# Old-state part of y in 128-row column tiles, with each head's state widened by zeros, and a new order of the steps

## The chip, the cores and the metric

The kernel runs on all 8 cores of one Trainium2 chip, each on one of the 8 sequences of the batch. No core talks to another. The time is device microseconds of the slowest core.

## The reference

For one sequence x (512 tokens by 512 features, f32), with 16 heads of 32, chunks of 128 tokens:

```
xn = layernorm(x)
q, k, v = split(xn @ w_qkv.T);  q, k -> [q cos, q sin], [k cos, k sin]      (64 per head)
for each chunk, for each head:
    scores = (q k^T) * diag_decay
    o      = scores v + (q * q_decay) state
    state  = block_decay * state + (k * k_decay)^T v
s = o @ w_proj.T
g = silu( (gelu(xn @ w_gating[0]) * (xn @ w_gating[1])) @ w_linear )         (inputs rounded to fp8 e4m3)
out = x + s * g
```

The change touches the second term of o, (q * q_decay) state.

## The kernel before, in words

The features of q, k and v are worked in four groups of 128 rows (G = 4), each with 4 heads of 32 rows (HG = 4, E = 32). Tokens are four chunks of 128 (C = 4, CH = 128). Each engine has its own list of steps, written out by hand in the table ORDER and read by `steps(engine)`; a step is a kind and a number, and engines meet through counting semaphores alone. A step of TensorE ("pe") is one of these:

- `xt` transposes a tile of xn; `qa`, `q`, `k`, `v` are the projections (q and k by group of 128 rows, v by chunk); `warm` and `spread` are small helpers at the start.
- `ffn.n` is one of 16 pieces of the gate and up products (8 matmuls of 512 columns, into gate_ps and up_ps, L741). ScalarE copies them out (`gate`, `up`) and does the gelu; VectorE multiplies, casts and rounds them (`mul`, `cast`, `act`).
- `kt.n` transposes rotated k of group n; `score.n` makes the scores of group n for 4 heads in 32-row by 128-column tiles (L764); VectorE multiplies by the decay (`st.n`, L606).
- `kv.n` makes the three chunks' new state terms in y_ps, in tiles of 128 rows by 32 columns (L776); `state.n` on VectorE runs the recurrence over the chunks and leaves three states of both parts (cos and sin) in `state`, 128 rows by 32 (L618, L621).
- `y.n` makes the output of group n in y_ps (512 tokens). `new_part` multiplies the values of a chunk by the decayed scores, 128 rows by 32 columns for each head (L788); `old_part` multiplies the state by q_dec (q times q_decay, step `qdec`), head by head, in tiles of 32 rows by 32 columns at the diagonal (L796). ScalarE copies y out (`yv.n`).
- `most` and `rest` are the output projection (L833), `lin.0` to `lin.3` the ffn's second product (L821).

Weights of the ffn come in 24 pieces of 512 KB through a ring of 5 (`load`, SyncE's queue); each is scaled (`scale`, on ScalarE or VectorE) and rounded (`round`, VectorE, L470), and `ffn.n` waits for a count of rounded pieces. The weights of q, k and v are split into a high and a low f16 half (`w_high` L411 and L557, `w_low` L511); w_low.8 to w_low.11 are those of v, and `v.0` waits for all four. `top`, `pair`, `diag`, `spread` and `w_scale` find the largest weight for the scale. `reduce`, `clamp`, `abs` and `table` make the sines and cosines, and `rotq` and `rotk` (L577) rotate q and k. `rstd` is done on GpSimd (L337, L339), `norm` on VectorE (L455).

y_ps is one bank shared by the k, kv and y steps; `wait_y_bank` waits for whoever reads the step before in that bank. `st` and `q_dec` have one buffer each, so st.n and qdec.n wait until y.(n-1) is done. The state has two buffers.

Of the kernel before, what the change touches and what calls it, by code (L numbers as in the profile page):

```python
# [69 lines left out]

ORDER = {
    "pe": """
        warm.0 warm.1 xt.0 xt.1 warm.2 xt.2 qa.0 xt.3 ffn.0 k.0 spread.0 ffn.1 q.0 ffn.2 q.1 spread.1 ffn.3 q.2
        spread.2 ffn.4 k.1 ffn.5 v.0 v.1 v.2 v.3 ffn.6 kt.0 k.2 score.0 ffn.7 kv.0 kt.1 ffn.8 kv.1 score.1 ffn.9
        y.0 ffn.10 k.3 kt.2 ffn.11 kv.2 score.2 ffn.12 y.1 ffn.13 q.3 kt.3 ffn.14 score.3 y.2 ffn.15 kv.3 most.0
        y.3 most.1 rest.0 rest.1 most.2 lin.0 lin.1 lin.2 lin.3 rest.2 most.3 rest.3
    """,
    "act": """
        angle.0 angle.1 turn.0 angle.2 angle.3 turn.1 xh.0 xf.0 xf.1 xh.1 xf.2 xh.2 x8.0 x8.1 x8.2 x8.3 xf.3
        abs.0 table.0 up.0 abs.1 gate.0 xh.3 scale.2 table.1 w_high.1 up.1 gate.1 scale.4 w_high.2 w_high.3 up.2  # L80
        gate.2 scale.3 gelu.0 gelu.1 gelu.2 gate.3 up.3 gelu.3 scale.5 w_high.5 w_high.6 w_high.7 w_high.8
        w_high.10 up.4 gate.4 gelu.4 scale.6 turn.2 turn.3 up.5 gate.5 vtok.0 gelu.5 abs.2 table.2 vtok.1 abs.3
        table.3 vtok.2 vtok.3 up.6 k_tok.0 gate.6 gelu.6 up.7 gate.7 gelu.7 k_tok.1 gate.8 gelu.8 up.8 scale.100
        gate.9 scale.13 up.9 gelu.9 yv.0 up.10 gate.10 gelu.10 scale.14 k_tok.2 gate.11 gelu.11 up.11 gate.12
        gelu.12 up.12 scale.104 yv.1 gate.13 gelu.13 up.13 k_tok.3 gate.14 gelu.14 up.14 yv.2 up.15 gate.15
        gelu.15 yv.3 ffnev.0 tanh.0 ffnev.1 tanh.1 ffnev.2 tanh.2 ffnev.3 tanh.3
    """,
    "dve": """
        bn.0 aggr.0 bn.1 aggr.1 norm.0 bn.2 aggr.2 norm.1 reduce.0 norm.2 bn.3 aggr.3 scale.0 round.0 norm.3
        clamp.0 xl.0 reduce.1 clamp.1 xl.1 xl.2 top.0 top.1 scale.1 pair.0 diag.0 round.1 rotk.0 w_scale.0  # L90
        w_scale.1 w_scale.2 w_scale.3 round.2 top.2 w_low.1 xl.3 rotq.0 w_low.2 top.3 pair.1 diag.1 round.3
        round.4 rotq.1 w_scale.4 w_scale.5 top.4 top.5 pair.2 diag.2 w_scale.6 w_scale.7 round.5 w_scale.8
        w_scale.9 w_scale.10 w_low.5 w_scale.11 old_back.0 w_high.9 w_low.8 w_low.9 w_high.11 w_low.10 w_low.11
        rotk.1 reduce.2 reduce.3 clamp.2 v_dec.0 w_low.3 scale.7 round.6 round.7 scale.9 clamp.3 w_low.6 w_low.7
        v_dec.1 rotq.2 v_dec.2 scale.8 round.8 round.9 scale.10 round.10 mul.0 cast.0 act.0 mul.1 mul.2 cast.1
        cast.2 rotk.2 act.1 act.2 mul.3 st.0 scale.11 state.0 round.11 cast.3 act.3 mul.4 mul.5 cast.4 act.4
        cast.5 act.5 scale.12 round.12 mul.6 cast.6 act.6 state.1 mul.7 mul.8 cast.7 cast.8 act.7 act.8
        scale.101 round.13 st.1 mul.9 cast.9 scale.102 mul.10 cast.10 round.14 rotk.3 act.9 act.10 scale.15
        state.2 round.15 mul.11 cast.11 act.11 round.100 round.101 round.102 scale.103 round.103 mul.12
        scale.105 round.104 round.105 cast.12 act.12 st.2 mul.13 scale.107 rotq.3 scale.106 round.106 round.107  # L100
        qdec.2 cast.13 act.13 mul.14 cast.14 act.14 st.3 state.3 qdec.3 mul.15 cast.15 act.15 gated.0 out.0
        gated.1 out.1 gated.2 out.2 gated.3 out.3
    """,
    "pool": """
        rstd.0 rstd.1 rstd.2 rstd.3 qdec.0 qdec.1
    """,
    "sp": """
        xload.0 xload.1 xload.2 w.0 xload.3 load.0 w.6 w.2 w.1 load.1 load.2 load.3 load.4 w.3 w.4 w.5 small.0
        load.5 load.6 load.7 decay.0 load.8 load.9 w_proj.0 load.10 load.11 load.12 load.13 load.14 load.15
        load.100 load.101 load.102 load.103 load.104 load.105 load.106 load.107 store.0 store.1 store.2 store.3  # L110
    """,
# [18 lines left out]
def build(nc, x, w_qkv, w_proj, w_gating, w_linear, ident_th_d, decay_d, dec_d, out):  # L130
    ctx = ExitStack()
    with ctx:
# [3 lines left out]
        def sem(name):  # L136
# [7 lines left out]
        decay = sb("decay", [P, HEADS, CH], F32)  # L144
        trig = sb("trig", [P, G, 2, T], F32)
        ident_th = sb("ident_th", [P, P + G], F32)
        dec = sb("dec", [P, G * CH + HEADS + G], F32)
        wmax = sb("wmax", [P, 3, 2], F32)
        wpair = sb("wpair", [P, 3], F32)
        wall = sb("wall", [P, 3], F32)  # L150
# [33 lines left out]
        ident, th = ident_th[:, 0:P], ident_th[:, P:P + G]  # L184
        qdec = dec[:, 0:G * CH].rearrange("p (g i) -> p g i", g=G)
        kdec, bdec = dec[:, G * CH:G * CH + HEADS], dec[:, G * CH + HEADS:G * CH + HEADS + G]
        w_stage = [flat8[:, 0:KB * DIM], flat8[:, KB * DIM:2 * KB * DIM], yT[:, :, :].rearrange("p a b -> p (a b)")]
        wdiag = k_tok[:, :, :, :].rearrange("p a b d -> p (a b d)")[:, 0:3 * P].rearrange("p (n k) -> p n k", n=3)
        res = xn
# [137 lines left out]
        def _(pool):  # L327
# [6 lines left out]
            for kind, n in steps("pool"):  # L334
                if kind == "rstd":
                    pool.wait_ge(ln_aggr, n + 1)
                    nc.gpsimd.tensor_scalar(var_eps[:, n:n + 1], mv[:, n, 1:2], EPS, None, ALU.add).then_inc(ln_var, 1)  # L337
                    pool.wait_ge(ln_var, n + 1)
                    nc.gpsimd.tensor_tensor(rstd[:, n:n + 1], var_eps[:, n:n + 1], expo[:, :], ALU.pow).then_inc(ln_rstd, 1)  # L339
                if kind == "qdec":  # L340
                    if n == 0:
                        pool.wait_ge(small_in, 16)
                    pool.wait_ge(q_ready, n + 1)
                    if n >= 1:

# [107 lines left out]
        def _(dve):  # L453
# [61 lines left out]
            for kind, n in steps("dve"):  # L515
# [65 lines left out]
                if kind == "v_dec":  # L581
                    if n == 0:
# [27 lines left out]
                if kind == "state":  # L610
                    dve.wait_ge(kv_done, n + 1)
                    if n >= 2:

                        dve.wait_ge(y_done, n - 1)
                    for c in range(C - 1):
                        new, old = (state[:, n % 2, i, :, :].rearrange("p a e -> p (a e)") for i in (c, max(c - 1, 0)))
                        if c == 0:
# [31 lines left out]
        def _(pe):  # L649
# [16 lines left out]
            for kind, n in steps("pe"):  # L666
# [111 lines left out]
                    ins.then_inc(kv_done, 1)  # L778
                if kind == "y":
                    pe.wait_ge(st_ready, n + 1)  # L780
                    pe.wait_ge(state_ready, (C - 1) * (n + 1))
                    pe.wait_ge(qdec_ready, n + 1)
                    wait_y_bank(kind, n)

                    def new_part(c, first):
                        for h in range(HG):
                            rows = slice(h * E, (h + 1) * E)
                            ins = nc.tensor.matmul(y_ps[rows, c * CH:(c + 1) * CH], v_tok[:, c, n * P + h * E:n * P + (h + 1) * E],  # L788
                                                   st[:, h, c, :], start=first, stop=c == 0 or not first)
                        return ins  # L790

                    def old_part(c, first):
                        for part in range(2):
                            for h in range(HG):
                                rows = slice(h * E, (h + 1) * E)
                                ins = nc.tensor.matmul(y_ps[rows, c * CH:(c + 1) * CH], state[rows, n % 2, c - 1, part, :],  # L796
                                                       q_dec[rows, part, c - 1, :], start=first and part == 0,
                                                       stop=not first and part == 1, tile_position=(h * E, h * E))
                        return ins

                    new_part(0, True)
                    new_part(1, True)
                    old_part(1, False)
                    old_part(2, True)
                    new_part(2, False)
                    new_part(3, True)
                    ins = old_part(3, False)
                    ins.then_inc(y_done, 1)
                if kind == "lin":
                    if n == 0:  # L810
# [28 lines left out]
def constants():  # L839
# [8 lines left out]
    sg = s.reshape(G, HG).T[head]  # L848
    qdec = np.exp(-sg[:, :, None] * (idx + 1.0)[None, None, :]).astype(np.float32)
    bdec = np.exp(-sg * CH).astype(np.float32)  # L850
    return {"decay": decay, "dec": np.concatenate([qdec.reshape(P, G * CH), kdec, bdec], axis=1)}


def laid_out(L0_attn_w_qkv, L0_attn_w_proj, L0_attn_theta, L0_ffn_w_gating, L0_ffn_w_linear):
# [25 lines left out]
```

## Time and profile before

| | us |
|---|---|
| median of 3 runs (136.72 to 138.51) | 137.17 |
| the profiled execution | 135.57 |
| its span, slowest core (core 2) | 133.8 |
| spans of the eight cores | 131.4 to 133.8 |

The time of an execution is the slowest core's span with 1.8 us around it (135.57 against 133.8). The span goes from the first to the last instruction. Matmuls overlap in the records: the start of the next one is a better measure of one than its own duration. The granted clock of TensorE was 0.993 to 1.000 on all cores, which is its level of 2.4 GHz.

### The profile page before, as it was taken

How to read it: one execution, taken by the hardware profiler on the slowest of the kernel's cores; microseconds unless marked ns; L12 is line 12 of the kernel's file. 1: busy time of each engine (PE TensorE's matmuls, PEld its weight loads, DVE VectorE, ACT ScalarE, POOL GpSimd, SP SyncE). 2: the span in 40 equal slices, each digit the busy share in tenths (PEclk: the TensorE clock that was granted, in tenths of full speed). 3: DMA queues.
4: the chain of work that ended last, by engine and by line, in shares of the span. 5: the costliest groups of instructions: out<-in, count | busy, mean ns of one | idle time of the engine just before them, and what ended most of it. 6: DMA issues, size and time to landing. Idle time of an engine off the chain costs nothing.

```text
span 133.8 us, 2983 instructions; the slowest of 8 cores (131.4 to 133.8 us)
## 1 busy us (share of the span) xinstructions
PE 125.2 (94%) x1212; PEld 66.2 (49%) x1212; DVE 96.1 (72%) x194; ACT 79.4 (59%) x127; POOL 9.1 (7%) x17
## 2 busy tenths in 40 slices
PE   6998989999999999999999949999999999999970
PEld 2366526454444445756664645557645444444420
DVE  0598999999999999999979893979393000255252
ACT  4599999999999976738577706636150200333300
POOL 2264000041000000000022000000000000000000
PEclk9999999999999999999999999999999999999998
DMA  3999999999998232744431457800000000022022
GB/s 83 238 334 386 398 244 163 331 413 332 331 318 290 32 137 69 250 162 157 143 110 65 156 143 205 256 37 5 5 0 5 0 0 0 0 78 78 0 78 78
DMA packets 6204, 20.44 MB, mean 153 GB/s; under 512 B 688, under 2 KB 816, under 8 KB 5936
## 3 DMA queue, kind: packets, MB, share of 16 engines
q1 hardware_dynamic: 6048, 20.20, 47.6%
q8 instruction: 9, 0.15, 0.5%
q10 hardware_dynamic: 144, 0.07, 0.2%
q14 instruction: 3, 0.02, 0.1%
HBM read 19.21 MB, written 1.05 MB: 151 GB/s over the span
## 4 chain that ended last, share of the span: by engine, by line
PE 65%; ACT 16%; DVE 9%; issue 3%; DMA 3%; DVEq 0%; ACTq 0%
PE s_ps L833 11%; PE s_ps L726 8%; PE gate_ps L741 8%; PE up_ps L741 7%; PE y_ps L714 6%; PE job_ps L821 5%; PE y_ps L796 5%; PE y_ps L788 3%; DMA ident_th<-in_ident_th 3%; PE s_ps L764 3%; PE up_ps L821 3%; PE gate_ps L821 3%; ACT wg L371 2%; PE s_ps L754 2%; PE job_ps L714 2%
## 5 line engine op out<-in xcount | busy, mean ns | idle before, releaser
L741 PE MATMUL gate_ps<-x,wg 128*128 128x512 fp8e4 (+1 forms) x68 | 16.7, 367 | 2.0 <-DVE wl L470 1.7
L741 PE MATMUL up_ps<-x,wg 128*128 128x512 fp8e4 x64 | 16.4, 379 | 0.0
L636 DVE SCALAR_TENSOR_TENSOR trig<-trig 128x512 bf16<-128x512 bf16 x4 | 2.8, 691 | 17.4 <-ACT trig L449 17.4
L833 PE MATMUL s_ps<-wpT,yT 128*128 128x512 f32 x32 | 14.4, 598 | 0.1
L440 ACT ACTIVATE act<-up_ps 128x512 bf16<-128x512 f32 x16 | 9.4, 585 | 6.2 <-PE up_ps L741 6.2
L440 ACT ACTIVATE gate<-gate_ps 128x512 bf16<-128x512 f32 x16 | 9.5, 592 | 6.0 <-PE gate_ps L741 5.5
L606 DVE TENSOR_TENSOR st<-s_ps,decay 128x2048 f32<-128x2048 f32 x4 | 9.2, 2289 | 2.7 <-PE y_ps L796 2.6
L407 ACT ACTIVATE gate<-gate 128x512 bf16<-128x512 bf16 x16 | 9.8, 626 | 0.3
L741 PEld LDWEIGHTS up_ps<-x,wg 128*128 128x128 f16 x64 | 6.3, 98 | 7.3
L741 PEld LDWEIGHTS gate_ps<-x,wg 128*128 128x128 f16 x68 | 5.9, 97 | 7.9 <-DVE wl L470 1.9
L833 PEld LDWEIGHTS s_ps<-wpT,yT 128*128 128x128 f32 x32 | 5.9, 190 | 6.8 <-issue 6.6
L446 ACT ACTIVATE trig<-job_ps 128x512 bf16<-128x512 f32 x2 | 1.2, 597 | 12.0 <-PE job_ps L821 12.0
L764 PE MATMUL s_ps<-q_rot,k_rot 32*128 32x128 f32 x256 | 8.3, 276 | 0.0
L627 DVE TENSOR_TENSOR act<-gate,act 128x512 bf16<-128x512 bf16 x16 | 6.4, 418 | 2.4 <-ACT act L440 2.2
L764 PEld LDWEIGHTS s_ps<-q_rot,k_rot 32*128 32x128 f32 x256 | 7.5, 186 | 0.9 <-issue 0.8
L371 ACT ACTIVATE wg<-ring 128x1024 f16<-128x1024 f32 x7 | 7.4, 1054 | 0.3 <-PE up_ps L741 0.3
L428 ACT ACTIVATE yT<-y_ps,old_back 128x512 f32<-128x512 f32 x3 | 2.1, 687 | 9.2 <-PE y_ps L796 9.2
L347 POOL TENSOR_TENSOR q_dec<-q_rot,dec 128x768 f32<-128x768 f32 x2 | 3.6, 1810 | 55.0 <-PE y_ps L796 38.8
L821 PE MATMUL job_ps<-wl,act 128*128 128x512 f16 x32 | 7.2, 379 | 0.0
L653 PE MATMUL gate_ps<-st 128*128 128x512 bf16 x14 | 5.9, 612 | 1.2 <-DVE st L458 1.2
L796 PE MATMUL y_ps<-q_dec,state 32*32 32x128 f32 x192 | 6.9, 272 | 0.0
L470 DVE TENSOR_SCALAR wg<-wg 128x1024 int16<-128x1024 int16 x16 | 6.5, 422 | 0.5
(109 smaller groups left out, 249.1 us busy)
## 6 DMA issues: line engine op xcount, KB each, us to landing
ring<-in_w_gating SPq DMA_DIRECT2D x16, 512.0 KB, 10.4
ring<-in_w_linear SPq DMA_DIRECT2D x8, 512.0 KB, 4.1
wl<-in_w_qkv SPq DMA_DIRECT2D x3, 512.0 KB, 9.2
xin<-in_x SPq DMA_DIRECT2D x4, 256.0 KB, 4.6
yT<-in_w_qkv SPq DMA_DIRECT2D x2, 512.0 KB, 18.1
decay<-in_decay SPq DMA_DIRECT2D x1, 1024.0 KB, 15.1
wpT<-in_w_proj SPq DMA_DIRECT2D x1, 1024.0 KB, 13.3
out<-xn SPq DMA_DIRECT2D x4, 256.0 KB, 2.0
```

What stands on the lines that cost most here:

```text
L371: nc.scalar.activation(piece_of(n), ring[:, slot, :], ACT.Copy, scale=F8).then_inc(act_scaled, 1)
L407: nc.scalar.activation(gate[:, n % GU_RING, :], gate[:, n % GU_RING, :], ACT.Gelu_apprx_tanh).then_inc(gelu_ready, 1)
L440: nc.scalar.activation(slot, ps[:, :], ACT.Copy, scale=1.0 / F8).then_inc(ready, 1)
L470: return nc.vector.tensor_scalar(bits, bits, RND16, RND16, ALU.add, ALU.subtract)
L606: nc.vector.tensor_tensor(st[:, :, :, :], s_ps[:, :, :].rearrange("p h (c i) -> p h c i", c=C), decay[:, n * HG:(n + 1) * HG, :].rearrange ...
L714: ins = nc.tensor.matmul(ps[:, toks], w[:, kb, :], xx[:, kb, toks], start=kb == 0 and m == 0, stop=kb == KB - 1 and m == len(parts) - 1)
L726: ins = nc.tensor.matmul(s_ps[:, n, :], xx[:, kb, toks], w[:, kb, cols], start=kb == 0 and m == 0, stop=kb == KB - 1 and m == 2)
L741: ins = nc.tensor.matmul(ps[:, c * CH:(c + size) * CH], wg8[:, n % W8_RING, i, kb, :], x8[:, c:c + size, kb, :], start=kb == 0, stop=kb == ...
L764: ins = nc.tensor.matmul(s_ps[:, h, toks], k_rot[rows, n, part, toks], q_rot[rows, n, part, toks], start=part == 0, stop=part == 1, tile_p ...
L796: ins = nc.tensor.matmul(y_ps[rows, c * CH:(c + 1) * CH], state[rows, n % 2, c - 1, part, :], q_dec[rows, part, c - 1, :], start=first and ...
L821: ins = nc.tensor.matmul(lin_ps[n][:, :], act8[:, k, n * P:(n + 1) * P], wl8[:, k, :], start=k == 0, stop=k == HT - 1)
L833: ins = nc.tensor.matmul(bank_part, yT[:, kb, n * P:(n + 1) * P], wpT[:, kb, cols], start=kb == 0, stop=kb == KB - 1)
```

## The change

The old-state part of y no longer uses 32 by 32 tiles. For each group a `wide` tensor is made of the state: for each of the 6 (chunk, part) pairs and each head, all 128 rows of the state times a 0/1 mask `own` that keeps only that head's 32 rows. A matmul of it with all 128 rows of q_dec gives the same sums, since the other heads' rows meet zeros. Its weights are 128 rows by 32 columns, as those of the new-token part. The y step goes chunk by chunk: new part, then both old parts. The multiply is a new step `pad.n` of 128 by 768 elements on GpSimd. `wide` has no memory of its own: for group 0 it lies in yT, for group g in k_rot of group g - 1, so pad.n waits for those to be used up. The state's buffer is now freed by `wide_ready` instead of `y_done`. The constant `dec` grows by 4 columns (the mask). The order of all steps is new; qdec.0 and qdec.2 are on VectorE, qdec.1 and qdec.3 on GpSimd (before: 0 and 1 on GpSimd, 2 and 3 on VectorE).

```diff
     "pool": """
-        rstd.0 rstd.1 rstd.2 rstd.3 qdec.0 qdec.1
+        rstd.0 rstd.1 rstd.2 rstd.3 pad.0 qdec.1 pad.1 pad.2 pad.3 qdec.3
...
+        own = dec[:, G * CH + HEADS + G:G * CH + HEADS + G + HG]
+        wide_size = (C - 1) * 2 * HG * E
+        wide = [(yT[:, 2:4, :].rearrange("p g t -> p (g t)") if g == 0 else
+                 k_rot[:, g - 1, :, :].rearrange("p a t -> p (a t)"))[:, 0:wide_size].rearrange(
+                     "p (n h e) -> p n h e", n=2 * (C - 1), h=HG) for g in range(G)]
...
+                if kind == "pad":
+                    pool.wait_ge(state_ready, (C - 1) * (n + 1))
+                    if n == 0:
+                        pool.wait_ge(small_in, 16)
+                        pool.wait_ge(wl_ready[V], G)
+                    else:
+                        pool.wait_ge(scores_done, n)
+                        pool.wait_ge(wide_ready, n)
+                    nc.gpsimd.tensor_tensor(
+                        wide[n], state[:, n % 2, :, :, :].rearrange("p c a e -> p (c a) e").rearrange("p n (h e) -> p n h e", h=1
+                                                                    ).to_broadcast([P, 2 * (C - 1), HG, E]),
+                        own.rearrange("p (n h e) -> p n h e", n=1, e=1).to_broadcast([P, 2 * (C - 1), HG, E]),
+                        ALU.mult).then_inc(wide_ready, 1)
...
                 if kind == "state":
                     dve.wait_ge(kv_done, n + 1)
                     if n >= 2:
-                        dve.wait_ge(y_done, n - 1)
+                        dve.wait_ge(wide_ready, n - 1)
...
                 if kind == "y":
                     pe.wait_ge(st_ready, n + 1)
-                    pe.wait_ge(state_ready, (C - 1) * (n + 1))
+                    pe.wait_ge(wide_ready, n + 1)
                     pe.wait_ge(qdec_ready, n + 1)
                     wait_y_bank(kind, n)
-                    def new_part(c, first):
+                    for c in range(C):
                         for h in range(HG):
                             rows = slice(h * E, (h + 1) * E)
                             ins = nc.tensor.matmul(y_ps[rows, c * CH:(c + 1) * CH], v_tok[:, c, n * P + h * E:n * P + (h + 1) * E],
-                                                   st[:, h, c, :], start=first, stop=c == 0 or not first)
-                        return ins
-                    def old_part(c, first):
-                        for part in range(2):
-                            for h in range(HG):
-                                rows = slice(h * E, (h + 1) * E)
-                                ins = nc.tensor.matmul(y_ps[rows, c * CH:(c + 1) * CH], state[rows, n % 2, c - 1, part, :],
-                                                       q_dec[rows, part, c - 1, :], start=first and part == 0,
-                                                       stop=not first and part == 1, tile_position=(h * E, h * E))
-                        return ins
-                    new_part(0, True)
-                    new_part(1, True)
-                    old_part(1, False)
-                    old_part(2, True)
-                    new_part(2, False)
-                    new_part(3, True)
-                    ins = old_part(3, False)
+                                                   st[:, h, c, :], start=True, stop=c == 0)
+                        if c >= 1:
+                            for part in range(2):
+                                for h in range(HG):
+                                    rows = slice(h * E, (h + 1) * E)
+                                    ins = nc.tensor.matmul(y_ps[rows, c * CH:(c + 1) * CH], wide[n][:, 2 * (c - 1) + part, h, :],
+                                                           q_dec[:, part, c - 1, :], start=False, stop=part == 1)
                     ins.then_inc(y_done, 1)
```

TensorE at the start, from qa.0 on, before (L690 is qa, L672 is xt.3, L741 ffn, L714 of y_ps is k.0, of job_ps q.0, L685 spread):

```order
L690 MATMUL job_ps<-k_rot,wl 128x256 x4
L672 MATMUL s_ps<-ident_th,xn 128x128 x4
L741 MATMUL gate_ps<-x,wg 128x256 x8
L741 MATMUL up_ps<-x,wg 128x512 x4
L714 MATMUL y_ps<-k_rot,wl 128x512 x4
L685 MATMUL s_ps<-k_tok,st 128x128
L741 MATMUL gate_ps<-x,wg 128x512 x4
L741 MATMUL up_ps<-x,wg 128x512 x4
L714 MATMUL job_ps<-k_rot,wl 128x256 x4
```

And after (L728 is qa, L723 spread, L779 ffn, L752 q.0 and then k.0):

```order
L728 MATMUL job_ps<-k_rot,wl 128x256 x4
L723 MATMUL s_ps<-k_tok,st 128x128
L779 MATMUL gate_ps<-x,wg 128x256 x8
L779 MATMUL up_ps<-x,wg 128x512 x4
L752 MATMUL job_ps<-k_rot,wl 128x256 x4
L779 MATMUL gate_ps<-x,wg 128x512 x4
L779 MATMUL up_ps<-x,wg 128x512 x4
L752 MATMUL y_ps<-k_rot,wl 128x512 x4
```

xt.3 now stands ahead of qa, spread.0 ahead of ffn.0, and q.0 and k.0 have changed places.

VectorE around the low halves of v's weights (w_low.8 to w_low.11), before; L577 is rotk.1, L564 and L566 are reduce.2:

```order
L557 TENSOR_SCALAR wh<-yT,wsc 128x4x128
L511 SCALAR_TENSOR_TENSOR wl<-yT,wsc,wh 128x4x128 x2
L557 TENSOR_SCALAR wh<-yT,wsc 128x4x128
L511 SCALAR_TENSOR_TENSOR wl<-yT,wsc,wh 128x4x128 x2
L577 SCALAR_TENSOR_TENSOR k_rot<-y_ps,trig 128x1024
L564 SCALAR_TENSOR_TENSOR trig<-trig 128x512
L566 SCALAR_TENSOR_TENSOR trig<-trig 128x512
```

And after; L665 are mul.0 to mul.2, L504 and L493 scale and round, L587, L589 and L592 reduce.1 to reduce.3 and clamp.1 to clamp.3:

```order
L580 TENSOR_SCALAR wh<-yT,wsc 128x4x128
L534 SCALAR_TENSOR_TENSOR wl<-yT,wsc,wh 128x4x128 x4
L665 TENSOR_TENSOR act<-gate,act 128x512 x3
L504 TENSOR_SCALAR wg<-ring 128x1024
L493 TENSOR_SCALAR wg<-wg 128x1024 x2
L504 TENSOR_SCALAR wg<-ring 128x1024
L493 TENSOR_SCALAR wg<-wg 128x1024
L587 SCALAR_TENSOR_TENSOR trig<-trig 128x512
L589 SCALAR_TENSOR_TENSOR trig<-trig 128x512
```

The four w_low stand in a row, and reduce.1, which stood ahead of them before, now stands behind.

TensorE at the end of the y steps, before (L741 is ffn.15, L776 kv.3, L833 most.0 and later most.1 to most.2, L788 and L796 y.3, L821 lin.0 and lin.1):

```order
L741 MATMUL gate_ps<-x,wg 128x512 x4
L741 MATMUL up_ps<-x,wg 128x512 x4
L776 MATMUL y_ps<-v_dec,k_tok 32x32 x24
L833 MATMUL s_ps<-wpT,yT 128x512 x3
L788 MATMUL y_ps<-st,v_tok 32x128 x8
L796 MATMUL y_ps<-q_dec,state 32x128 x16
L788 MATMUL y_ps<-st,v_tok 32x128 x8
L796 MATMUL y_ps<-q_dec,state 32x128 x8
L833 MATMUL s_ps<-wpT,yT 128x512 x8
L821 MATMUL job_ps<-wl,act 128x512 x16
L821 MATMUL gate_ps<-wl,act 128x512 x16
```

And after, from the last matmuls of y.2 on (L826 and L832 are the new-token and the old-state part, L847 is lin.0, L859 most.0 and later most.1 to most.2, q_dec with k_rot is the widened state):

```order
L832 MATMUL y_ps<-q_dec,k_rot 32x128 x8
L847 MATMUL job_ps<-wl,act 128x512 x16
L859 MATMUL s_ps<-wpT,yT 128x512 x3
L826 MATMUL y_ps<-st,v_tok 32x128 x8
L832 MATMUL y_ps<-q_dec,k_rot 32x128 x8
L826 MATMUL y_ps<-st,v_tok 32x128 x4
L832 MATMUL y_ps<-q_dec,k_rot 32x128 x8
L826 MATMUL y_ps<-st,v_tok 32x128 x4
L832 MATMUL y_ps<-q_dec,k_rot 32x128 x8
L859 MATMUL s_ps<-wpT,yT 128x512 x8
L847 MATMUL gate_ps<-wl,act 128x512 x16
```

lin.0 has moved from behind y.3 to behind y.2; kv.3 has moved ahead of score.3 and y.2.

## Rows read from the trace of the kernel before

**Rows 1.** The page: busy share of TensorE, and the chain that ended last, by engine.

```profile
PE 125.2 (94%) x1212; PEld 66.2 (49%) x1212; DVE 96.1 (72%) x194; ACT 79.4 (59%) x127; POOL 9.1 (7%) x17
...
PE 65%; ACT 16%; DVE 9%; issue 3%; DMA 3%; DVEq 0%; ACTq 0%
```

**Rows 2.** Waits of TensorE: us in total, times, longest.

```profile
PE gate_ps L741 <- DVE wl L470: 1.7, 1, 1.7
...
PE s_ps L754 <- DVE st L606: 0.2, 1, 0.2
```

**Rows 3.** The chain that ended last, at y.0: start us, us, what.

```profile
66.51 0.57 PE y_ps L788 x16
67.08 1.00 PE y_ps L796 x32
68.09 0.57 PE y_ps L788 x16
68.66 0.57 PE y_ps L796 x16
```

**Rows 4.** Timeline of TensorE and its loads: start, us, what [idle before].

```profile
61.09 1.03 PE L741 MATMUL up_ps<-x,wg 128*128 128x512 fp8e4 x4
62.05 0.63 PE L776 MATMUL y_ps<-v_dec,k_tok 128*32 128x32 f32 x48
62.61 2.07 PE L764 MATMUL s_ps<-q_rot,k_rot 32*128 32x128 f32 x64
...
67.01 0.81 PEld L796 LDWEIGHTS y_ps<-q_dec,state 32*32 32x32 f32 x32 [0.20 <-issue]
```

**Rows 5.** Timeline of GpSimd, qdec.1.

```profile
69.41 1.81 POOL L347 TENSOR_TENSOR q_dec<-q_rot,dec 128x768 f32<-128x768 f32 x1 [38.85 <-PE y_ps L796]
```

**Rows 6.** ffn.12 and VectorE, core 2; ffn.12, core 0; instruction queues 77:78 (core 2), 72:73 (core 0).

```profile
78.84 1.09 DVE L470 TENSOR_SCALAR wl<-wl 128x1024 int16<-128x1024 int16 x3
80.33 1.04 PE L741 MATMUL gate_ps<-x,wg 128*128 128x512 fp8e4 x4 [1.74 <-DVE wl L470]
...
78.06 1.04 PE L741 MATMUL gate_ps<-x,wg 128*128 128x512 fp8e4 x4
...
q8 instruction: 1, 0.02, 11.2%
...
q8 instruction: 1, 0.02, 6.0%
```

**Rows 7.** Timelines of VectorE and, last row, TensorE (v.0), core 2, the start.

```profile
12.67 0.55 DVE L455 TENSOR_SCALAR xn<-xin,mv,rstd 128x512 f32<-128x512 f32 x1 [0.46 <-POOL rstd L339]
...
14.07 0.68 DVE L564 SCALAR_TENSOR_TENSOR trig<-trig 128x512 f32<-128x512 f32 x1
...
15.51 0.43 DVE L569 TENSOR_SCALAR trig<-trig 128x512 f32<-128x512 f32 x1
...
18.77 0.68 DVE L481 TENSOR_SCALAR wg<-ring 128x1024 f16<-128x1024 f32 x1
...
22.06 0.42 DVE L470 TENSOR_SCALAR wg<-wg 128x1024 int16<-128x1024 int16 x1
...
25.41 0.75 DVE L511 SCALAR_TENSOR_TENSOR wl<-wl,wsc,wh 128x512 f16<-128x512 f32 x1
...
28.62 1.22 DVE L577 SCALAR_TENSOR_TENSOR q_rot<-job_ps,trig 128x1024 f32<-128x1024 f32 x1
...
35.28 0.48 DVE L557 TENSOR_SCALAR wh<-yT,wsc 128x512 f16<-128x512 f32 x1
...
37.53 1.41 DVE L511 SCALAR_TENSOR_TENSOR wl<-yT,wsc,wh 128x512 f16<-128x512 f32 x2
...
39.48 0.38 PE L726 MATMUL s_ps<-wh,xh 128*128 128x512 f16 x1
```

More of the change, by code:

```diff
@@ L72 @@
     "pe": """
[L73 to L76, printed above, removed]
+        warm.0 warm.1 xt.0 xt.1 warm.2 xt.2 xt.3 qa.0 spread.0 ffn.0 q.0 ffn.1 k.0 ffn.2 spread.1 q.1 spread.2
@@ L77 @@
+        ffn.3 k.1 ffn.4 v.0 v.1 ffn.5 v.2 ffn.6 v.3 ffn.7 kt.0 q.2 ffn.8 kv.0 score.0 k.2 kt.1 ffn.9 kv.1
+        score.1 ffn.10 y.0 ffn.11 k.3 kt.2 ffn.12 score.2 kv.2 ffn.13 y.1 ffn.14 q.3 kt.3 ffn.15 kv.3 score.3
+        y.2 lin.0 most.0 y.3 most.1 rest.0 rest.1 most.2 lin.1 lin.2 lin.3 rest.2 most.3 rest.3
     """,
     "act": """
-        angle.0 angle.1 turn.0 angle.2 angle.3 turn.1 xh.0 xf.0 xf.1 xh.1 xf.2 xh.2 x8.0 x8.1 x8.2 x8.3 xf.3
-        abs.0 table.0 up.0 abs.1 gate.0 xh.3 scale.2 table.1 w_high.1 up.1 gate.1 scale.4 w_high.2 w_high.3 up.2
@@ L81 @@
[L81 to L85, printed above, removed]
@@ L86 @@
-        gelu.15 yv.3 ffnev.0 tanh.0 ffnev.1 tanh.1 ffnev.2 tanh.2 ffnev.3 tanh.3
+        angle.0 angle.1 angle.2 turn.0 turn.1 xh.0 xf.0 xf.1 xh.1 turn.2 x8.0 x8.1 x8.2 x8.3 xh.2 xh.3 xf.2 xf.3
+        scale.1 angle.3 gate.0 up.0 scale.2 abs.0 table.0 gate.1 up.1 turn.3 gelu.0 gate.2 gelu.1 scale.3 up.2
+        gelu.2 scale.4 up.3 gate.3 w_high.9 w_high.10 w_high.11 scale.6 gelu.3 up.4 gate.4 gelu.4 vtok.0 vtok.1
+        up.5 abs.1 gate.5 gelu.5 table.1 gate.6 up.6 vtok.2 gelu.6 vtok.3 abs.2 up.7 scale.11 gate.7 abs.3
@@ L87 @@
+        k_tok.0 table.2 table.3 w_high.7 gate.8 up.8 gelu.7 gelu.8 k_tok.1 scale.100 gate.9 gelu.9 up.9 up.10
+        gate.10 gelu.10 scale.14 yv.0 up.11 gate.11 gelu.11 scale.103 k_tok.2 gate.12 up.12 gelu.12 scale.104
+        scale.105 gate.13 gelu.13 up.13 yv.1 scale.107 up.14 gate.14 gelu.14 k_tok.3 gate.15 gelu.15 up.15 yv.2
+        ffnev.0 tanh.0 yv.3 ffnev.1 tanh.1 ffnev.2 tanh.2 ffnev.3 tanh.3
     """,
     "dve": """
-        bn.0 aggr.0 bn.1 aggr.1 norm.0 bn.2 aggr.2 norm.1 reduce.0 norm.2 bn.3 aggr.3 scale.0 round.0 norm.3
@@ L90 @@
[L90 to L99, printed above, removed]
@@ L100 @@
-        scale.105 round.104 round.105 cast.12 act.12 st.2 mul.13 scale.107 rotq.3 scale.106 round.106 round.107
-        qdec.2 cast.13 act.13 mul.14 cast.14 act.14 st.3 state.3 qdec.3 mul.15 cast.15 act.15 gated.0 out.0
-        gated.1 out.1 gated.2 out.2 gated.3 out.3
+        bn.0 aggr.0 bn.1 aggr.1 norm.0 bn.2 norm.1 aggr.2 bn.3 aggr.3 top.0 norm.2 norm.3 top.1 xl.0 pair.0 xl.1
+        diag.0 scale.0 round.0 xl.2 xl.3 reduce.0 round.1 clamp.0 w_scale.0 w_scale.1 w_scale.2 w_high.1 w_low.1
@@ new lines @@
+        round.2 w_scale.3 top.2 top.3 rotq.0 pair.1 rotk.0 diag.1 top.4 w_scale.4 w_scale.5 top.5 pair.2 diag.2
+        round.3 w_scale.6 w_high.5 w_low.5 round.4 w_scale.7 w_scale.8 w_scale.9 w_scale.10 w_scale.11
+        old_back.0 w_high.8 w_low.8 w_low.9 w_low.10 w_low.11 mul.0 mul.1 mul.2 scale.5 round.5 round.6 scale.7
+        round.7 reduce.1 reduce.2 reduce.3 clamp.1 clamp.2 clamp.3 scale.8 round.8 v_dec.0 v_dec.1 w_high.2
+        w_high.3 w_low.2 rotk.1 w_low.3 rotq.1 scale.10 v_dec.2 mul.3 mul.4 mul.5 mul.6 scale.9 round.9 round.10
@@ new lines @@
+        round.11 w_high.6 w_low.6 qdec.0 state.0 rotq.2 st.0 w_low.7 mul.7 rotk.2 scale.12 round.12 scale.13
+        round.13 state.1 mul.8 mul.9 cast.0 cast.1 cast.2 cast.3 cast.4 cast.5 cast.6 cast.7 cast.8 cast.9
+        scale.101 act.0 act.1 mul.10 st.1 scale.15 cast.10 mul.11 cast.11 rotk.3 scale.102 round.14 round.15
+        round.100 round.101 round.102 round.103 mul.12 state.2 round.104 cast.12 act.2 act.3 act.4 act.5 act.6
+        act.7 act.8 act.9 act.10 st.2 qdec.2 mul.13 scale.106 mul.14 act.11 cast.13 cast.14 rotq.3 act.12 act.13
@@ L103 @@
+        act.14 round.105 round.106 round.107 state.3 mul.15 cast.15 act.15 st.3 gated.0 out.0 gated.1 out.1
+        gated.2 out.2 gated.3 out.3
     """,
     "pool": """
-        rstd.0 rstd.1 rstd.2 rstd.3 qdec.0 qdec.1
+        rstd.0 rstd.1 rstd.2 rstd.3 pad.0 qdec.1 pad.1 pad.2 pad.3 qdec.3
     """,
     "sp": """
-        xload.0 xload.1 xload.2 w.0 xload.3 load.0 w.6 w.2 w.1 load.1 load.2 load.3 load.4 w.3 w.4 w.5 small.0
+        xload.0 xload.1 xload.2 xload.3 w.6 w.1 w.0 load.0 load.1 load.2 w.2 w.3 w.4 w.5 load.3 load.4 small.0
@@ L146, in build @@
         ident_th = sb("ident_th", [P, P + G], F32)
-        dec = sb("dec", [P, G * CH + HEADS + G], F32)
+        dec = sb("dec", [P, G * CH + HEADS + G + HG], F32)
         wmax = sb("wmax", [P, 3, 2], F32)
@@ L235, in build @@
             sem("state_ready"), sem("y_ready"))
+        wide_ready = sem("wide_ready")
         gate_done, up_done, gate_bf, up_bf, gelu_ready, act_bf, act_f16, act_ready = (
@@ L587, in _ @@
                         kdec[:, :].rearrange("p (h b) -> p h b", b=1).to_broadcast([P, HEADS, E]), ALU.mult).then_inc(vd_ready, 1)
+                if kind == "pad":
+                    dve.wait_ge(state_ready, (C - 1) * (n + 1))
+                    if n == 0:
+                        dve.wait_ge(small_in, 16)
+                        dve.wait_ge(wl_ready[V], G)
+                    else:
+                        dve.wait_ge(scores_done, n)
+                        dve.wait_ge(wide_ready, n)
+                    nc.vector.tensor_tensor(
+                        wide[n], state[:, n % 2, :, :, :].rearrange("p c a e -> p (c a) e").rearrange("p n (h e) -> p n h e", h=1
+                                                                    ).to_broadcast([P, 2 * (C - 1), HG, E]),
+                        own.rearrange("p (n h e) -> p n h e", n=1, e=1).to_broadcast([P, 2 * (C - 1), HG, E]),
+                        ALU.mult).then_inc(wide_ready, 1)
                 if kind == "qdec":
@@ L850, in constants @@
     bdec = np.exp(-sg * CH).astype(np.float32)
-    return {"decay": decay, "dec": np.concatenate([qdec.reshape(P, G * CH), kdec, bdec], axis=1)}
+    own = (head[:, None] == np.arange(HG)[None, :]).astype(np.float32)
+    return {"decay": decay, "dec": np.concatenate([qdec.reshape(P, G * CH), kdec, bdec, own], axis=1)}
 def laid_out(L0_attn_w_qkv, L0_attn_w_proj, L0_attn_theta, L0_ffn_w_gating, L0_ffn_w_linear):
```

## The prediction

> **What bounds the kernel now.** I read the page's busy table first, then the chain of waits, then what TensorE waits for, and last the timelines. TensorE is busy 94% of the span and the chain that ends last is 65% TensorE [rows 1]; ScalarE's and VectorE's shares of it lie ahead of about 33 us. From there to the last matmul TensorE runs nearly without a break. So a change gains what it takes out of TensorE's own sequence, plus the waits that it closes there, and loses the waits that it opens. VectorE, ScalarE and GpSimd count only where TensorE stands still for them. The waits that matter: 1.7 us ahead of one gate matmul and 0.2 us ahead of a transpose [rows 2]. All else that TensorE waits for lies in the first 34 us.
>
> **The y step itself.** It has 40 matmuls, of which each f32 one shows as two records. The chain cuts the first into 0.57, 1.00, 0.57 and 0.57 us [rows 3], and the next starts right behind: 2.72 us. A piece of 16 records is two groups of four column tiles, the piece of 32 is four groups. Two groups more cost 1.00 - 0.57 = 0.43 us, about 0.22 us a group, so a piece of two groups is 0.44 us of work and 0.13 us for entering it: weights of the new shape do not load until the old shape's last matmul has run ("[0.20 <-issue]" in the load row [rows 4]). Four pieces enter four times. In the new step all 40 matmuls have one shape, 128 rows by 32 columns: ten groups, 2.2 us, and one entry, 0.13: 2.33 us. It saves 3 x 0.13 = 0.39 us, and over the four steps 1.56 us.
> Is 0.22 us a group good for the new shape? The old-state part so far used 32 by 32 tiles, the new-token part 128 by 32, and a piece of two groups takes 0.57 us in both [rows 3]. That no group gets slower is what this shows. A long run in the new shape is in the kv step: 48 records in 0.56 us between its row and the next one's start [rows 4], 12 on each column tile, 0.047 us each. The matmul of 32 columns may take a quarter of the 0.11 us that 128 columns take (0.22 us a group over two records), so at most 0.02 us of each record is a load that nothing hides. On 20 records for each tile of a y step that is 0.4 us, which would eat the saving whole. So the y term lies between 0 and -1.56 us; the pair of equal pieces is the nearer row, and I take -1.56.
> The page TensorE: Matmul & The Clock Gate of the Trainium skill (Part 3, the mechanism) says that a weight load passes matmuls in flight only where its row group differs. All tiles of the new shape have all row groups, so by it loads would stand bare. By kv's row the trace does not bear it out beyond 0.02 us a record; its full price is the second rival below.
> The page TensorEngine Tiling (Array Packing) of the Trainium skill (Tiling Modes, Key Properties) says that changing the mode, and not merely the tile, drains the engine; by this rule the trace agrees.
>
> **Fewer entries between steps.** The new order puts kv.0 right ahead of score.0, and kv.3 ahead of score.3 and y.2, where kv.0 and kv.3 stood between ffn and others. The last up matmul ahead of kv.1 starts its group of four at 61.09; four at 0.216 us end at 61.95, and kv starts at 62.05 [rows 4]: 0.10 us for going from full width to tiles. Two such entries go: -0.20 us (0 to -0.3).
>
> **The widened state.** Four multiplies of 128 by 768 are added on GpSimd, and the q_dec steps are dealt anew (0 and 2 on VectorE, 1 and 3 on GpSimd; before 2 and 3 on VectorE). One multiply of that size takes 1.81 us there [rows 5]; the broadcast operands could make it 3. y.0 needs state.0 plus one pad: state.0 follows kv.0, and between kv.0 and y.0 stand score.0 2.0, k.2 2.6, kt.1 0.7, ffn.9 1.7, kv.1 0.6, score.1 2.0, ffn.10 1.7 = 11 us. pad.1 queues behind qdec.1, which waits for y.0; behind y.0 stand ffn.11, k.3, kt.2, ffn.12, score.2, kv.2, ffn.13, 12 us against 3.6. The tightest is qdec.3: it can start when y.2 is done, and lin.0 (3.45) and most.0 (2.7) stand ahead of y.3, 6.1 us against 1.8. So GpSimd costs nothing, up to pads of 4 us. With lin.0 behind y.2 in their place, lin.0 needs all 16 act steps: mul.15 waits for gelu.15, some 1.8 us behind ffn.15, and VectorE then needs 1.1 us; kv.3, score.3 and y.2 give 5. It costs nothing.
>
> **The waits of the second half.** The 0.18 us of kt.1 for st.0 [rows 2] goes, as k.2 (2.6 us) now stands between score.0 and kt.1 and st takes 2.3. The 1.74 us at ffn.12 needs more care. The row names VectorE's rounding of linear pieces [rows 6], which ffn.12 does not need (its own piece was rounded long ahead), so another thing held it. On core 0, the fastest, there is no such wait; its instruction queue moved a packet in 72 to 73 us, whereas core 2 moved its own in 77 to 78 [rows 6], just ahead of the standstill. I read it as TensorE running out of instructions, with the dense score and kv stretch behind it. In the new order ffn.12 stands ahead of score.2 and kv.2, and the same count of instructions is passed at another place. I take the wait as gone (-1.74) and keep both ends: 0 (it comes back elsewhere) and -1.74.
>
> **The start.** Here the new order loses. v.0 needs w_low.11 on VectorE and stands now behind ffn.4, while q.2 and ffn.5 moved behind it. Before, w_low.11 ends at 38.94 and v.0 starts at 39.48 [rows 7]. Of VectorE's steps ahead of w_low.11 the new order takes away two reduce halves (0.68 each), clamp 0.43, scale.1 0.68, a round 0.42, w_low.2 0.75 and rotq.1 1.22, less 0.08 of overlap with the next each: 4.30 us; it adds one w_high, 0.40 [rows 7]. That gives 35.04. To it come waits: norm.3 now follows norm.2 directly and both wait on GpSimd, whose add-and-power pair takes about 1.46 us for each tile, so norm.3 starts near 11.3 instead of 10.3 (+0.5 net of the 0.46 that stood there [rows 7]); and dependent small steps that now have nothing between them, 0.6 by my stepping through. So w_low.11 ends near 36.1, and TensorE, by the same stepping, also ends ffn.4 there (its waits are at spread.0, ffn.0 to 15.8 and spread.2 to 29.7). Before, 39.48 had q.2 (2.6) and ffn.5 (1.72) done besides; 36.1 + 4.32 = 40.42. That is +0.94 us. Its ends: 0, if no wait is added, and +1.4.
> Later joins in the new order have margins under 0.5 us in my stepping (kt.0 behind vtok.3, kt.1 behind st.0, kv.1 behind rotk.2). I put +0.2 us for them (0 to 1).
>
> **The sum.** -1.56 - 0.20 - 0.18 - 1.74 + 0.94 + 0.20 = -2.54 us. Behind y.3 both orders have the same work up to the last store, apart from lin.0 that is done, so this comes out of the end. The profiled execution took 135.57 us for its span of 133.8: 133.0 after. The runs shown have a median of 137.17, 1.6 us above it; the same difference from there gives 134.6 us, -1.9%. What a measurement of this kernel can tell from no change is about 2%, so the forecast lies at the edge of it.
>
> **Rivals.**
> 1. The instruction wait comes back at another dense place. For it: the cores differ by it, so it turns on small shifts, and the same count of instructions has to be brought in; against it: core 0 has none at all. Sum -2.54 + 1.74 = -0.80: 136.4 us.
> 2. Slower: loads of one shape stand bare. From the third group of a y step on each record pays its load, 0.105 us, on its own tile: 16 records, 1.7 us less the 0.39, +1.3 a step. It decides from 0.03 us a record up, where the total is no gain at all. -2.54 + 1.56 + 5.2 = +4.2: 141.4 us. Against it is kv's row.
> 3. Slower, milder: the start loses 1.4, the instruction wait comes twice and the thin joins cost 1.0: -2.54 + 0.46 + 3.48 + 0.8 = +2.2: 139.4 us.
> 4. The order does what it says but the y step gains nothing, the entry being paid between groups: -2.54 + 1.56: -1.0, 136.2 us.
>
> **How the numbers follow.** Forecast 0.52, rival 1 0.26, rival 4 0.08, rival 3 0.10, rival 2 0.04. Within the forecast, the start's term between 0 and +1.4 moves it from 133.4 to 135.1, and other ends take it to 133. A little over two thirds of its chance is beyond 134.4, where 2% begins: 0.37 faster. Rivals 1 and 4 and the rest of the forecast are within 2%: 0.51, with part of rival 3. Slower 0.12. The range from 132.8 to 137.7 leaves out the two slower rivals and little at the low end.
>
> **What would show it.** Right: the four y steps 2.3 us each in the chain, with one idle row of the loads each; no wait of TensorE over 0.3 us behind 37 us; v.0 near 36; y.3 about 0.9 us later than before with lin.0 done. Wrong: y steps of 2.7 or more (term one), a wait named with a long finished releaser ahead of an ffn or y (rival 1), v.0 behind 37, or y.3 waiting for the widened state or q_dec.

## The result and the profile after

The changed kernel takes 139.3 us (median of 20 runs, 137.07 to 141.74), the kernel before 136.9 us (median of 20 runs, 135.34 to 139.55). The ratio is 1.0132, 95% interval 1.009 to 1.0174: slower by 1.3%, which is under 2% but clear of no change. The comparison behind this ratio leaves disturbed executions out, which is why it is smaller than that of the two medians. Forecast were 134.6 us and a gain. The profiled executions took 135.57 us before and 137.43 after, 1.86 us more; their slowest core's span is 133.8 and 135.6.

The view of the cores, kernel after (span, mean granted clock):

```profile
core 0: 130.4 us, clock 1.000
core 1: 135.6 us, clock 1.000
core 2: 135.6 us, clock 0.996
core 3: 135.0 us, clock 0.987
core 4: 133.8 us, clock 0.982
core 5: 130.7 us, clock 0.994
core 6: 135.2 us, clock 1.000
core 7: 132.8 us, clock 1.000
```

Here is the first thing to see: 5.2 us between the fastest and the slowest core, where it was 2.4 (131.4 to 133.8). All do the same work on data of the same size. The fastest core is 1.0 us faster than before, the slowest 1.8 us slower. Where nothing disturbed it the change gained, and something that strikes core by core took more than that back.

The page's busy table and chain, kernel after, against [rows 1]:

```profile
PE 123.9 (91%) x1212; PEld 67.4 (50%) x1212; DVE 97.1 (72%) x195; ACT 82.3 (61%) x128; POOL 14.1 (10%) x21
...
PE 76%; ACT 12%; issue 4%; DMA 3%; DVE 2%; DVEq 0%; ACTq 0%
```

In this profiled execution TensorE is busy 1.3 us less in a span that is 1.8 us longer: it stands still more. What it waits for on core 2, the longest waits, against [rows 2]:

```profile
PE s_ps L802 <- issue: 2.2, 2, 1.2
PE y_ps L814 <- issue: 1.8, 1, 1.8
...
PE s_ps L792 <- ACT v_tok L438: 0.3, 1, 0.3
```

The named releaser is "issue": no semaphore that the profile knows. The timeline of TensorE on core 2 shows where (score.0, then score.1, then score.2 with kv.2; the bracket is the idle time before the row):

```profile
57.44 1.82 PE L802 MATMUL s_ps<-q_rot,k_rot 32*128 32x128 f32 x51
60.42 0.72 PE L802 MATMUL s_ps<-q_rot,k_rot 32*128 32x128 f32 x13 [1.16 <-issue]
63.69 0.84 PE L792 MATMUL s_ps<-ident_th,k_rot 128*128 128x128 f32 x6
...
66.75 1.39 PE L802 MATMUL s_ps<-q_rot,k_rot 32*128 32x128 f32 x38
69.17 1.05 PE L802 MATMUL s_ps<-q_rot,k_rot 32*128 32x128 f32 x26 [1.02 <-issue]
70.14 1.04 PE L779 MATMUL gate_ps<-x,wg 128*128 128x512 fp8e4 x4
...
83.09 0.56 PE L814 MATMUL y_ps<-v_dec,k_tok 128*32 128x32 f32 x40
85.42 0.27 PE L814 MATMUL y_ps<-v_dec,k_tok 128*32 128x32 f32 x8 [1.76 <-issue]
85.62 1.04 PE L779 MATMUL gate_ps<-x,wg 128*128 128x512 fp8e4 x4
```

All three lie inside a step. score.0 does 51 of its 64 records and stops; kv.2 does 40 of 48 and stops. All semaphores of a step are waited for ahead of its first matmul, so no data, buffer or bank can stop it there. On core 0 the same steps run through:

```profile
56.88 2.07 PE L802 MATMUL s_ps<-q_rot,k_rot 32*128 32x128 f32 x64
...
61.52 0.84 PE L792 MATMUL s_ps<-ident_th,k_rot 128*128 128x128 f32 x6
...
79.53 0.63 PE L814 MATMUL y_ps<-v_dec,k_tok 128*32 128x32 f32 x48
80.09 1.04 PE L779 MATMUL gate_ps<-x,wg 128*128 128x512 fp8e4 x4
```

The cost is read from starts, since the bracket counts from modelled ends. From score.0 to kt.1: 63.69 - 57.44 = 6.25 us on core 2, 61.52 - 56.88 = 4.64 on core 0: 1.61 us. score.1: 70.14 - 66.75 = 3.39 where a score step takes 2.00: 1.39 us. kv.2: 85.62 - 83.09 = 2.53 against 80.09 - 79.53 = 0.56: 1.97 us. Together 4.97 us, where the one standstill of before cost 1.80 (76.53 to 80.33, 3.80 us for a score step of 2.00).

### The profile page after: what moved, and what is told of

Same layout as the page of the kernel before. It is cut to its first block, busy times and chain, and to the rows that moved or that the text cites. A ratio compares the mean times of both kernels' runs of the same rounds, so it can differ in the third digit from the quotient of the medians.

```text
span 135.6 us, 2993 instructions; the slowest of 8 cores (130.4 to 135.6 us)
## 1 busy us (share of the span) xinstructions
PE 123.9 (91%) x1212; PEld 67.4 (50%) x1212; DVE 97.1 (72%) x195; ACT 82.3 (61%) x128; POOL 14.1 (10%) x21
## 4 chain that ended last, share of the span: by engine, by line
PE 76%; ACT 12%; issue 4%; DMA 3%; DVE 2%; DVEq 0%; ACTq 0%
PE s_ps L859 10%; PE gate_ps L779 9%; PE up_ps L779 9%; PE y_ps L752 8%; PE job_ps L752 7%; PE s_ps L802 7%; PE job_ps L847 5%; PE y_ps L832 4%; PE s_ps L764 4%; PE y_ps L826 3%; DMA ident_th<-in_ident_th 3%; PE gate_ps L847 3%; PE up_ps L847 3%; PE s_ps L792 2%; PE y_ps L814 2%
## 5 line engine op out<-in xcount | busy, mean ns | idle before, releaser
L779 PE MATMUL gate_ps<-x,wg 128*128 128x512 fp8e4 (+1 forms) x68 | 16.5, 367 | 0.5 <-DVE wg L493 0.5
L779 PE MATMUL up_ps<-x,wg 128*128 128x512 fp8e4 x64 | 16.4, 379 | 0.0
L859 PE MATMUL s_ps<-wpT,yT 128*128 128x512 f32 x32 | 14.3, 595 | 0.0
L802 PE MATMUL s_ps<-q_rot,k_rot 32*128 32x128 f32 x256 | 9.1, 279 | 2.2 <-issue 2.2
L680 DVE SCALAR_TENSOR_TENSOR xn<-s_ps,trig 128x512 f32<-128x512 f32 x4 | 2.8, 691 | 10.5 <-PE s_ps L859 10.4
L779 PEld LDWEIGHTS up_ps<-x,wg 128*128 128x128 f16 x64 | 6.3, 98 | 7.3
L779 PEld LDWEIGHTS gate_ps<-x,wg 128*128 128x128 f16 x68 | 6.2, 98 | 6.8 <-issue 1.0
L802 PEld LDWEIGHTS s_ps<-q_rot,k_rot 32*128 32x128 f32 x256 | 8.0, 186 | 3.1 <-issue 3.0
L859 PEld LDWEIGHTS s_ps<-wpT,yT 128*128 128x128 f32 x32 | 6.0, 190 | 6.7 <-issue 6.4
L665 DVE TENSOR_TENSOR act<-gate,act 128x512 bf16<-128x512 bf16 x16 | 6.2, 417 | 1.7 <-ACT gate L430 1.7
L847 PE MATMUL job_ps<-wl,act 128*128 128x512 f16 x32 | 7.2, 379 | 0.0
L504 DVE TENSOR_SCALAR wg<-ring 128x1024 f16<-128x1024 f32 x9 | 7.1, 789 | 0.0
L357 POOL TENSOR_TENSOR k_rot<-state,dec 128x768 f32<-128x768 f32 x3 | 4.6, 1543 | 19.4 <-DVE state L659 19.4
L493 DVE TENSOR_SCALAR wg<-wg 128x1024 int16<-128x1024 int16 x16 | 6.4, 422 | 0.2
L469 ACT ACTIVATE trig<-gate_ps 128x512 bf16<-128x512 f32 x1 | 0.6, 597 | 9.8 <-PE gate_ps L847 9.8
```

The costliest lines, as they stand in the source:

```text
L493: return nc.vector.tensor_scalar(bits, bits, RND16, RND16, ALU.add, ALU.subtract)
L504: nc.vector.tensor_scalar(piece_of(n), ring[:, slot, :], F8, None, ALU.mult).then_inc(dve_scaled, 1)
L665: nc.vector.tensor_tensor(up, gate[:, n % GU_RING, :], up, ALU.mult).then_inc(act_bf, 1)
L779: ins = nc.tensor.matmul(ps[:, c * CH:(c + size) * CH], wg8[:, n % W8_RING, i, kb, :], x8[:, c:c + size, kb, :], start=kb == 0, stop=kb == ...
L802: ins = nc.tensor.matmul(s_ps[:, h, toks], k_rot[rows, n, part, toks], q_rot[rows, n, part, toks], start=part == 0, stop=part == 1, tile_p ...
L847: ins = nc.tensor.matmul(lin_ps[n][:, :], act8[:, k, n * P:(n + 1) * P], wl8[:, k, :], start=k == 0, stop=k == HT - 1)
```

## Experiments: none was run

No kernel was run on a chip behind the prediction, so nothing was taken away, doubled or undone on purpose. What follows rests on the two profiled executions with eight cores each: the cores run the same program, some with the standstills and some without, and that comparison is as near to an experiment as this case has. Four variants would help with what stays open, and were not tried: the new y step in the old order; the new order with the old y step; and the changed kernel with 56 or with 120 instructions more on TensorE ahead of its first real step, in time that it waits anyway, which would move every later step against the portions in which instructions arrive.

**What stopped TensorE.** The view of DMA queues has two queues of kind "instruction": q8, with 9 packets and 0.15 MB in both kernels, and q14, with 3 packets and 0.02 MB. I take q8 for TensorE's, which has by far the longest list (2424 records of matmuls and loads, 1212 each); what follows bears it out. On core 2 of the kernel after, packets of it lie in 58 to 59, 66 to 67 and 83 to 84 us:

```profile
q8 instruction: 1, 0.02, 6.0%
...
q8 instruction: 1, 0.02, 6.3%
...
q8 instruction: 1, 0.02, 5.5%
```

In the trace they begin at 58.18, 66.75 and 83.11. TensorE goes on at 60.42, 69.17 and 85.42: 2.2 to 2.4 us behind each. Before, the packet at 77.28 took nearly twice the time (11.2% of a microsecond of 16 engines, 1.8 us, against 6.0%, 1.0 us [rows 6]), and TensorE went on at 80.33, 3.0 us behind. Over all cores of both profiled executions there are 20 standstills of this kind, six before and fourteen after. In every one TensorE goes on 1.1 to 1.5 us behind the end of a packet of q8.

It also stops at the same places of its list every time. The view of windows counts what had begun while TensorE stood (busy us of each engine, in brackets the records, PE and PEld first). Core 2 after, in its three standstills, and core 2 before:

```profile
0.00:60.00 60.00, 55.37 (x337) 28.18 (x337) 51.67 (x106) 51.43 (x83) 5.84 (x16) 1.00 0.81 256
0.00:68.80 68.80, 63.10 (x462) 32.91 (x463) 59.08 (x118) 57.78 (x91) 5.84 (x16) 1.00 0.73 231
0.00:85.00 85.00, 77.59 (x714) 42.25 (x714) 71.70 (x147) 68.14 (x106) 9.07 (x18) 1.00 0.68 216
...
0.00:80.00 80.00, 75.94 (x714) 41.09 (x714) 71.65 (x154) 63.83 (x102) 9.07 (x17) 1.00 0.70 220
```

That is 674, 925 and 1428 records, the same on every core that stood; these three counts are called places below. With TensorE's wait instructions counted too it is 699, 955 and 1467: 256 and twice 256 apart. The 1428 is the telling one. Both kernels stop there, before at the first matmul of ffn.12, after inside kv.2, although other steps stand there. A wait for data belongs to a step; this one belongs to a count of instructions. So in [rows 6] too the standstill was one of instructions, and the VectorE line in its bracket only the last thing that had happened. That it stood at a step's first matmul there made it look like a wait for data.

**Which cores it strikes.** How many records TensorE has passed when a packet comes is in the same view, from 0 to the quarter of a microsecond in which the packet starts. The fifth packet, after, on core 0 and on core 2:

```profile
0.00:73.75 73.75, 70.30 (x590) 37.33 (x591) 66.05 (x135) 62.03 (x98) 8.60 (x18) 1.00 0.73 233
0.00:83.00 83.00, 76.93 (x674) 41.80 (x674) 71.43 (x147) 66.42 (x105) 9.07 (x18) 1.00 0.69 218
```

and the fifth packet before, core 0 and core 2:

```profile
0.00:72.75 72.75, 69.57 (x587) 36.88 (x588) 65.56 (x137) 60.84 (x98) 8.98 (x17) 1.00 0.72 229
0.00:77.25 77.25, 74.60 (x674) 39.94 (x678) 69.01 (x145) 63.83 (x102) 9.07 (x17) 1.00 0.70 223
```

The fifth packet is the one ahead of the place at 1428. In these rows it comes at 1175 to 1181 records, or only at 1348 to 1352, in both kernels. Before, cores 0 and 3 have the early one (1175 each) and no wait at ffn.12; the six others (1319 to 1352) have it. After, cores 0 and 5 (1181 and 1187) have no standstill at all, and the six others (1304 to 1348) stand at kv.2. The second packet (place 674) and the third (place 925) part the cores once more: after, cores 0, 4, 5 and 7 have them at 417 to 441 and at 671 to 719 records and run through score.0 and score.1; cores 1, 2 and 6 have them at 572 to 612 and at 832 to 848 and stand in both for 0.7 to 1.3 us by the bracket. Core 3 has them at 479 and 800 and stands 0.16 and 0.75. The count alone does not decide: before, cores 0, 5, 6 and 7 had the second packet as late as 506 to 571 records and ran through, because TensorE reached 674 only 1.5 to 2.5 us behind the packet's end. What decides is the time between the packet's end and TensorE's arrival at the place. In the 20 standstills it goes on 1.1 to 1.5 us behind the end; wherever it ran through one of the three places, the packet had ended 1.5 us or more ahead. That is shown on sixteen cores of two executions.

**Why the new order has more of it.** This is not shown. The near explanation is that kv (96 matmuls and loads in 0.56 us) and score (128 in 2.00 us) pass records fastest, and that the new order joins kv.0 to score.0. The record bears out little of it. Before, the place at 674 lies in kv.0, that at 925 in score.1 right behind kv.1, that at 1428 right behind score.2; after, they lie in score.0 behind kv.0, in score.1 behind kv.1, and in kv.2 behind score.2. So the place at 925 was in such a pair in both orders. TensorE needed 4.9 us from 674 to 925 before (58.99 to 63.94, core 2), and needs 7.4 us after on core 0, which stood nowhere (58.33 to 65.69). So the new order gives the packet for 925 more time, and still TensorE stood at 925 on four cores after and on none before. What differs is when the packet starts: the third one at 708 to 723 records on all eight cores before, but at 800 to 848 on the four cores that stood after. The first two standstills lie ahead of y.0, so the form of the y step did not stop TensorE there. For the third, order and y step are not parted. The order alone with the old y step would do that, and was not run.

**What stays open.** Why a packet is late on one core and early on another, and more often in the new kernel. For the third packet it is not the weight traffic in its way. Core 2 after has it only at 66.75, core 0 at 60.77. The answer of the DMA view for 60 to 67 us, core 2 after (40 slices, busy tenths, and the two queues that moved):

```profile
DMA  9933510000000000000000000000000000000030
...
q1 hardware_dynamic: 72, 0.23, 10.2%
q8 instruction: 1, 0.02, 0.9%
```

From about 61.2 us to the packet the core's DMA engines were idle. So the packet was not held up on them; I take it that it was asked for late, and what makes it so no row tells.

## Why the prediction was wrong, step by step

**The y step: right in size.** 2.33 us were forecast. The timeline of y.0, core 2, first row, the last, and the next step:

```profile
71.97 0.65 PE L826 MATMUL y_ps<-st,v_tok 128*32 128x128 f32 x16
72.43 0.62 PE L832 MATMUL y_ps<-q_dec,yT 128*32 128x128 f32 x16
72.87 0.40 PE L826 MATMUL y_ps<-st,v_tok 128*32 128x128 f32 x8
...
73.74 0.62 PE L832 MATMUL y_ps<-q_dec,yT 128*32 128x128 f32 x16
74.30 1.04 PE L779 MATMUL gate_ps<-x,wg 128*128 128x512 fp8e4 x4
```

74.30 - 71.97 = 2.33 us; the other three take 2.32. The loads now have an idle bracket at the step's start and none inside:

```profile
71.97 0.38 PEld L826 LDWEIGHTS y_ps<-st,v_tok 128*32 128x32 f32 x16 [0.42 <-issue]
72.33 0.46 PEld L832 LDWEIGHTS y_ps<-q_dec,yT 128*32 128x32 f32 x16
72.76 0.24 PEld L826 LDWEIGHTS y_ps<-st,v_tok 128*32 128x32 f32 x8
```

Against 2.72 [rows 3, 4] the four steps save 1.6 us. The second rival, loads that stand bare, is out: each 8 records take 0.22 us from start to start. The rule of the Trainium skill (TensorE: Matmul & The Clock Gate, Part 3) that a load passes matmuls in flight only in another row group does not hold here; tiles that share all rows keep the pace, and the measurement decides. The fourth rival is out with it.

**The widened state: right.** Timeline of GpSimd, core 2, pad.3 and qdec.3, against [rows 5]:

```profile
98.77 1.58 POOL L357 TENSOR_TENSOR k_rot<-state,dec 128x768 f32<-128x768 f32 x1 [10.50 <-DVE state L659]
101.70 1.82 POOL L370 TENSOR_TENSOR q_dec<-q_rot,dec 128x768 f32<-128x768 f32 x1 [1.35 <-PE y_ps L832]
...
107.59 0.64 PE L826 MATMUL y_ps<-st,v_tok 128*32 128x128 f32 x16
```

A pad takes 1.47 to 1.58 us, less than q_dec, and the tightest join has q_dec ready at 103.5 for y.3 at 107.59. lin.0 behind y.2 waited for nothing.

**The start: near, but different from core to core.** +0.94 us were forecast. w_low.11 ends at 35.6 and v.0 starts at 35.75 on core 2, against 36.1; with q.2 and ffn.5 added (4.32), 40.07 against 39.48: +0.59. But on cores 1, 3, 4 and 7 TensorE waited 1.5 to 2.5 us for the last normalised tiles, where no core had over 0.6 before. VectorE shows why, core 4 after; L560 is top.0, L478 norm.2 and norm.3:

```profile
8.95 0.18 DVE L544 BATCH_NORM_AGGREGATE mv<-stats 128x2 f32<-128x6 f32 x1
11.51 0.69 DVE L560 TENSOR_REDUCE wmax<-wl 128x1 f32<-128x512 f32 x1 [2.38 <-DMA wl<-in_w_qkv]
12.11 1.00 DVE L478 TENSOR_SCALAR xn<-xin,mv,rstd 128x512 f32<-128x512 f32 x2
```

x was there, and its statistics done, at 9.1 us, and GpSimd's part at 10.1. The new order puts top.0, which needs weights of q, k and v, ahead of norm.2 and norm.3, and on these cores the weights came late; before, top.0 stood behind all four norm steps. The prediction's account of the start does not have this wait: it stepped only core 2's times through, where top.0 waited for nothing. On cores 3 and 4 the granted clock also fell to its lower level, 1.2 GHz, behind this wait (mean 0.51 on core 4 from 12.8 to 16.3 us). kt.0 starts at 52.49, 52.65 and 53.25 on cores 7, 3 and 4, and at 51.22 to 52.20 on the others. In the profiled execution these are not the slowest cores, by luck. In 16 of the other 19 executions, and in six of the eight shortest of them, the slowest core is one with a mean granted clock of 0.969 to 0.988. So a part of the 139.3 us may be owed to the start; how much, no trace shows.

**Waits of the second half.** kt.1's 0.18 went as said, and a like one came, 0.33 for v_tok at kt.0, over the 0.2 put down for such joins and within its ends of 0 to 1.

**The step that failed** is "I take the wait as gone (-1.74) and keep both ends: 0 (it comes back elsewhere) and -1.74". I had read the cause of ffn.12's standstill as instructions running out. Then I priced it as one wait that either stays or goes with ffn.12, because "the same count of instructions is passed at another place". The count is what it is bound to: record 1428 lies behind score.2 in both orders, and moving ffn.12 ahead of score.2 only put kv.2 there. The bound was wrong on the other side too, since TensorE can stand at every 256th instruction whose packet is late, and not at one. The first rival had one standstill, the third two; it came three times, 4.97 us for 1.80, so the term is +3.17 instead of -1.74. On core 2 of the profiled execution nearly the whole miss is that term, as the sum with measured terms shows: +0.59 (start) - 1.60 (y) - 0.20 (entries, as forecast) + 3.17 (instructions) + 0.33 - 0.18 (kt.0, kt.1) - 0.14 (a wait of before ahead of most.0, which is gone) = +1.97 us. The last matmul ends at 131.71 instead of 129.73 in the chain, 1.98 later. On core 0, without any standstill in either kernel, the forecast without that term is -0.80, and the span went from 131.4 to 130.4.

The second mistake is one of the metric. The time is the slowest core's. Two of eight cores without the wait, before, said that the wait differs from core to core; the slowest of eight then will mostly have it.

Three sums of the prediction are off and decide nothing: the steps behind y.0 add up to 11.0 us, not 12; without the start's term 134.6 becomes 133.7, not 133.4; and with 16 bare loads a step the second rival reaches no gain at 0.04 us a record, not 0.03.

## What to carry to other kernels

Where TensorE stands still for a releaser that had no reason to hold it, look at the instruction queue's packets, at the count of instructions passed, and at the other cores. A packet that ended 1.1 to 1.5 us ahead of the restart, the same count on every core that stood, and cores that had the packet earlier and ran through, tell a lack of instructions from a wait for data. Price such a thing by the places that lie 256 instructions apart, and not by the step at which it showed: moving the step does not move the place. Whether spreading the dense f32 steps helps is not shown here. One tile shape for a whole step is worth having by itself (0.13 us for each change of shape saved). And where a list of steps is put in a new order, ask of each step that waits for a transfer what now stands behind it, on the core where the transfer comes last.

## What the runs showed of the hardware that I had not expected

- TensorE can stand still inside a step, between two matmuls without a semaphore, for 1.4 to 2.0 us, three times in one execution. It does so at fixed counts of its instructions, 256 or twice 256 apart, and goes on 1.1 to 1.5 us behind the end of an instruction packet. The Trainium skill (Runtime: NRT & Kernel Launch, Instruction fetch mechanics) says that instructions come in blocks of 256, fetched while the present one runs, and that the cost of a boundary is mostly hidden. The distance of the places agrees; hidden at all of them it is on two cores of eight only, in each kernel.
- The same program on eight cores falls into kinds by how early the packets come (1175 to 1187 or 1304 to 1352 records at the fifth), and the cores of one execution differ by up to 5 us in span.
- A GpSimd multiply of 128 by 768 with two broadcast operands took 1.47 to 1.58 us, that with one such operand 1.81.
